# Eight gathers issued before the first scatter, into rows that are free by then

## The diff under test

The eight gathers of tiles 7 to 10 are taken out of the list behind the scatters of tiles 0 to 3 and issued in one run behind the last clear, with a wait for the first stage's last transposes and a semaphore of their own. They write to rows of `hs` instead of the ring `xg`, and the two places that read the gathered rows take them from there for these tiles. The third turn of four tiles is unrolled, since its tiles are now named one by one, and later waits on `gathered` count one turn less.

```diff
+        GATHERS_AHEAD = SLOTS + 3
+        EARLY_TILES = range(GATHERS_AHEAD, GATHERS_AHEAD + SLOTS)
+        hs_rows = [hs[:, b, j, :] for b in range(SLOTS) for j in range(ROWS)]
+        early_rows = {(t, d): hs_rows[2 * k + d] for k, t in enumerate(EARLY_TILES) for d in range(2)}
...
-            for t in range(2 * SLOTS):
+            for t in range(3 * SLOTS):
                 step(t, t // SLOTS, t % SLOTS)
-            with engine.Fori(2, TILES // SLOTS - 2) as i:
+            with engine.Fori(3, TILES // SLOTS - 2) as i:
...
+        def rows_in(t, b, d):
+
+            return early_rows[t, d] if isinstance(t, int) and t in EARLY_TILES else xg[d][b]
...
+            pool.wait_ge(hT_ready, GROUPS)
+            for (t, d), rows in early_rows.items():
+                nc.gpsimd.indirect_dma_start(
+                    out=rows, out_offset=None, in_=x,
+                    in_offset=bass.IndirectOffsetOnAxis(ap=gather_cols[:, t, d:d + 1], axis=0)).then_inc(early_in, 16)
             for t in range(TILES):
                 for d in range(2):
                     scatter(t, d)
-                    if t + GATHERS_AHEAD < TILES:
+                    if t + GATHERS_AHEAD < TILES and t + GATHERS_AHEAD not in EARLY_TILES:
                         gather(t + GATHERS_AHEAD, d)
...
-                ins = nc.scalar.activation(g[:, b, d, :], xg[d][b], ACT.Relu, bias=e_b[:, b, d:d + 1], scale=e_r[:, b, d:d + 1])
+                ins = nc.scalar.activation(g[:, b, d, :], rows_in(t, b, d), ACT.Relu, bias=e_b[:, b, d:d + 1], scale=e_r[:, b, d:d + 1])
...
-                dve.wait_ge(gathered[b], turn * 32 + 32)
+                if isinstance(t, int) and t in EARLY_TILES:
+                    dve.wait_ge(early_in, 2 * SLOTS * 16)
+                elif isinstance(t, int) and t < GATHERS_AHEAD:
+                    dve.wait_ge(gathered[b], turn * 32 + 32)
+                else:
+                    dve.wait_ge(gathered[b], turn * 32)
                 for d in range(2):
-                    ins = v.bn_stats(e_stats[:, b, d, :], xg[d][b])
+                    ins = v.bn_stats(e_stats[:, b, d, :], rows_in(t, b, d))
```

More of the change, by code:

```diff
@@ L261, in build @@
         gathered = [sem(f"gathered_{b}") for b in range(SLOTS)]
+        early_in = sem("early_in")
         cols_ready, idxT_ready = sems("cols_ready idxT_ready")
@@ L482, in _ @@
             clears(2, 8)
-            GATHERS_AHEAD = SLOTS + 3
             def gather(t, d):
```

## The program it belongs to

```python
h = relu(layernorm(x))                       # x: 50000 x 256, float32
# one GNN layer on h; 25000 edges src -> dst, dst sorted
h = (h - mean(h, 0)) * rsqrt(var(h, 0) + 1e-5) * gamma + beta
feat_in, feat_out = h @ W_in + b_in, h @ W_out + b_out
a_in  = segment_sum(feat_in[src]  * iw[:, None], dst, 50000)
a_out = segment_sum(feat_out[dst] * ow[:, None], src, 50000)
xi = concatenate((a_in, a_out), 1) @ W_x2i + b_x2i
hh = h @ W_h2h
i_i, i_n = split(xi, 2, 1);  h_i, h_n = split(hh, 2, 1)
gate, new = sigmoid(i_i + h_i), tanh(i_n + h_n)
out = x + new + gate * (h - new)
```

## Baseline

| | |
|---|---|
| median of three runs | 2354.18 us (2352.68 to 2354.53) |
| the profiled execution's own time, its span | 2355.46 us, 2353.8 us |
| busy share of the span: PE, DVE, ACT, POOL | 90%, 91%, 66%, 75% |
| scatters (L501), 392 | 618.1 us busy, 1577 ns each |
| gathers (L487), 392 | 387.8 us busy, 989 ns each |
| share of the chain of waits: DMA, POOL, issue | 50%, 39%, 9% |
| DMA queue 0 (POOL's), share of 16 engines | 52.3% |
| DMA queue 1 (SyncE's), share of 16 engines | 31.9% |

### Its profile

The page is one execution under the profiler, slowest core; times in us unless marked ns, Lnnn a source line. Parts: engine busy times, 40 slices in busy tenths (PEclk is TensorE's granted clock), DMA queues, the critical chain, the costliest instruction groups (busy, mean ns, idle before and its releaser), DMA issues.

```text
span 2353.8 us, 39575 instructions
## 1 busy us (share of the span) xinstructions
PE 2118.7 (90%) x9840; PEld 1600.4 (68%) x9840; DVE 2148.2 (91%) x7506; ACT 1546.1 (66%) x3065; POOL 1758.2 (75%) x1203
## 2 busy tenths in 40 slices
PE   3766655999999999999999999997999998999997
PEld 3555534777777777777777777775777776777775
DVE  6999985899999999999999999995999998999998
ACT  4777753666666666666666666665777765777764
POOL 3211124788888888888888888886899999999998
PEclk8655567999999999999999999998999999999999
DMA  9999999777777777777777777777898987999885
GB/s 387 416 419 420 418 403 339 128 123 124 123 124 124 124 124 123 124 123 124 123 125 123 125 123 125 123 126 136 269 293 298 302 289 253 297 304 294 294 294 181
DMA packets 141175, 517.19 MB, mean 220 GB/s; under 512 B 20248, under 2 KB 20764, under 8 KB 109968
## 3 DMA queue, kind: packets, MB, share of 16 engines
q0 software_dynamic: 90096, 257.63, 52.3%
q1 hardware_dynamic: 50976, 258.38, 31.9%
HBM read 258.94 MB, written 256.98 MB: 219 GB/s over the span
## 4 chain that ended last, share of the span: by engine, by line
DMA 50%; POOL 39%; issue 9%; DVE 2%; POOLq 1%; PE 0%; ACT 0%; SPq 0%
DMA pre_gates<-pres,rows_u 35%; DMA pre_gates<-pres 15%; POOL pres L487 9%; POOL hs L531 6%; POOL hs L536 5%; POOL g L541 5%; POOL pre_gates L501 4%; POOL M L531 3%; POOL M L536 3%; POOL merge L541 2%; POOL more_results L541 2%; DVE psum L992 1%; POOLq L500 0%; DMA pres<-in_L_gnn_b_x2i 0%; DMA pres<-pre_gates 0%
## 5 line engine op out<-in xcount | busy, mean ns | idle before, releaser
L501 POOL DMA_INDIRECT pre_gates<-pres,rows_u x392 | 618.1, 1577 | 150.1 <-issue 120.1
L487 POOL DMA_INDIRECT pres<-in_x,gather_cols x392 | 387.8, 989 | 119.6 <-DMA pre_gates<-pres,rows_u 98.7
L1115 PE MATMUL psum<-Wh_hi,gT_hi 128*128 128x512 f32 (+1 forms) x782 | 327.9, 419 | 11.7 <-DVE gT_lo L983 7.5
L1115 PE MATMUL psum<-M_hi,gT_hi 128*128 128x512 f32 x784 | 327.5, 418 | 0.1
L1116 PE MATMUL psum<-Wh_lo,gT_hi 128*128 128x512 f32 (+1 forms) x782 | 312.3, 399 | 0.0
L1117 PE MATMUL psum<-Wh_hi,gT_lo 128*128 128x512 f32 (+1 forms) x782 | 312.1, 399 | 0.0
L1117 PE MATMUL psum<-M_hi,gT_lo 128*128 128x512 f32 x784 | 312.0, 398 | 0.0
L1116 PE MATMUL psum<-M_lo,gT_hi 128*128 128x512 f32 x784 | 310.8, 396 | 0.0
L624 ACT COPY pres<-psum 128x512 f32<-128x512 f32 x196 | 115.0, 587 | 286.8 <-DVE in_lo L858 286.8
L1077 PE MATMUL psum<-ident,hs 128*128 128x128 f32 (+1 forms) x782 | 185.8, 417 | 121.1 <-ACT hs L560 120.9
L466 POOL DMA_DIRECT2D pre_gates<-pres x93 | 50.9, 547 | 286.7 <-DMA pre_gates<-pres 286.6
(11 more groups left out here) (178 smaller groups left out, 5589.1 us busy)
## 6 DMA issues: line engine op xcount, KB each, us to landing
pre_gates<-pres POOLq DMA_DIRECT2D x98, 1024.0 KB, 11.7
pres<-pre_gates SPq DMA_DIRECT2D x97, 1024.0 KB, 6.4
xs<-in_x SPq DMA_DIRECT2D x50, 512.0 KB, 8.4
out<-g SPq DMA_DIRECT2D x49, 512.0 KB, 7.1
xs<-in_x SPq DMA_DIRECT2D x24, 1024.0 KB, 9.3
pres<-in_x SPq DMA_DIRECT2D x24, 1024.0 KB, 9.1
Wx<-in_x SPq DMA_DIRECT2D x24, 512.0 KB, 9.8
out<-merge SPq DMA_DIRECT2D x24, 512.0 KB, 8.0
```

The source lines that it names most:

```text
L487: nc.gpsimd.indirect_dma_start(out=xg[d][t % SLOTS], out_offset=None, in_=x, in_offset=bass.IndirectOffsetOnAxis(ap=gather_cols[:, t, d:d ...
L501: nc.gpsimd.indirect_dma_start(out=pre, out_offset=bass.IndirectOffsetOnAxis(ap=rows_u[:, t % SLOTS, d:d + 1], axis=0), in_=pre_new[d][t % ...
L1115: mm(to, left_hi, right_hi, start=first, stop=False)
```

## Forecast, written ahead of the run

The prediction took POOL to bound the second stage from tile 4 on. Tile 4 at 417 against 420.84 us gave a 3.8 us gain, carried undiminished to a forecast of 2350.5 us, range 2345.5 to 2354.5 us.

## On the chip

Change in run time: +0.18%.

The changed kernel took 2356.4 us (median of 22 runs, 2352.47 to 2360.39) against 2352.32 us for the kernel before (22 runs of the same series, 2348.57 to 2355.16). The ratio is 1.0018, with a 95% interval of 1.0011 to 1.0024: slower by about 4.1 us, where 3.8 us faster was forecast. The profiled executions themselves stood only 1.2 us apart (2356.65 against 2355.46 us), since single executions scatter by several microseconds, mostly behind the edge stage: from the scatter in of tile 189, near the end of the edge stage, to the end of the span the ten profiled kernels of this document took between 753.5 and 758.9 us, without order. Where in the edge stage time went is therefore read from the rows, how much the whole lost from the medians.

What follows compares the result with a forecast made beforehand.

Steps and rivals of the forecast that it cites:

- Then three steps of about 7, 7 and 6 us, for the queue is shorter: First four tiles: after tile 1 at 397 us, scatters without gathers queue less, so tile 4 starts at 417 against 420.84 us.
- Tile 4 onward keeps its pace: Second stage from tile 4 to the last gathers: 6.35 us a tile stays, so the earlier gain reaches the end undiminished.
- POOL bounds the stage from tile 4 on: Second stage: POOL alternates scatters and gathers with only 0.30 us between, about 3.17 us a pair; its buffers hold other engines back.
- The gathers just fit where POOL idles: Behind the clears: eight gathers, some 10.5 us, fit POOL's 11.5 us wait; first scatter still starts near 389.7 to 390.5 us.
- The strongest way to the other side: Gathers and clears hold the transfer engines, first scatter lands 6 us late, x loads collide with tiles 4 and 5: 5 us slower.

## Looking back

### Why the prediction was wrong

**The main cause of the measured outcome.** The changed kernel is 4.1 us slower (2356.4 against 2352.32 us). Of the 4.92 us by which its profiled execution was behind at tile 189, 3.49 us arose between tile 4 and tile 189, because every gather there costs POOL (GpSimd, which makes the transfers) 15 ns more (1005 against 990 ns) in the edge stage, in which POOL never rests for longer than the 0.30 us between two transfers. The other 1.43 us were lost ahead of tile 4. With all of the change in place but the eight gathers issued at their old places, gathers took 990 ns, tile 189 started where it did before the change (1596.57 against 1596.63 us), and the ratio was 1.0002. One more semaphore alone (1.0002) and the third turn unrolled alone (0.9996) cost nothing clear of the noise, and gathers took 989 and 992 ns. That the order of POOL's transfers ahead of the steady part (430 to 1590 us) sets the pace of all that follow is shown. The moment at which tiles 0 to 4 run does not set it: with SyncE's loads held back, tile 4 started 6.7 us earlier without the change and 10.0 us earlier with it, and the gathers took 992 and 1007 ns. By what means the order does it is not shown: with the eight gathers both early and again at the old places the gathers took 992 ns in the mean but the scatters 1581 instead of 1575 ns; with them at neither place the gathers took 1002 ns; both ran at the slow 6.374 to 6.376 us a tile. The instruction, its buffers and the number of POOL's instructions ahead of tile 4 (434 in the trace) are the same in the slow changed kernel and the quick one before it. What in POOL's making of a transfer keeps such a memory stays open.

**"Then three steps of about 7, 7 and 6 us, for the queue is shorter": wrong, and the larger miss.** The prediction took tile 1 at 397 us and tile 4 at 417 us, 3.8 us earlier than before. Tile 1 came at 396.46 us, but the three steps behind it took 11.91, 8.55 and 5.35 us, together 25.8 us instead of 20, and tile 4 came at 422.27 us. Four tiles took 31.29 us without gathers and 31.18 us with them. What bounds them is the landing of each scatter in while SyncE loads 4 MB of x: the loads start when the first scatter has landed, in both kernels. With these loads held back until the scatter in of tile 4 had landed, the four tiles took 25.86 us with the gathers and 22.22 us without, so the 3.6 us that the prediction hoped for do exist, where nothing collides. In the collision, the scatter in of tile 1 was 11.13 us on its way, against 8.89 us in the kernel before: what left the queue brought no scatter forward. From 398 to 401 us POOL's queue moved no packet and SyncE's had 96.2% of the transfer engines' time; from 403 to 407 us the two had 51.4% and 54.1%. That the gathers in between are not what sets this time shows in the kernel with them both early and at the old places, where this scatter took 10.62 us. The Trainium skill says, in "DMA: Bandwidth & Descriptors", section "SWDGE vs HWDGE vs iDMA", that transfers made by GpSimd and by the hardware generator feed different queues inside each engine, and that the engine takes turns between them. The near-equal shares from 403 to 407 us agree with that. Why the scatter's packets began to move only after 401 us, when it was issued at 396.46 us, is not shown.

**"Tile 4 onward keeps its pace": wrong by 3.5 us.** The prediction took the duration of a gather as a constant of the instruction, and so this term as 0, without a reason beyond the rows before. It moved by 1.5%, and the term measured 3.49 us of loss. The only sign in the rows before was that the gather behind the first scatter took 1.04 us and later ones 0.99 us. Together with tile 4 (3.8 us earlier forecast, 1.43 us later measured, a miss of 5.3 us) this is the whole distance from the forecast at tile 189.

**"POOL bounds the stage from tile 4 on": right.** Its transfers follow one another at 0.30 us with and without the change, and 15 ns more in one of two instructions came out in the total. In a chain of 370 pairs (a gather and a scatter) without slack, 13 ns a pair is 4.8 us, of which 1.3 us came back from shorter gaps.

**"The gathers just fit where POOL idles": right for POOL, wrong for the transfers.** POOL issued the last of them at 387.01 us; the eight took 9.8 us, where the prediction reckoned "some 10.5" (its own 8 x 1.34 us are 10.7). But the wait of 11.5 us was no rest of the transfer engines, which were moving the last clears. The gathers shared them, and the first scatter, which needs the clears landed, started 14.7 us after the last clears' issue instead of 13.1 us, at 390.98 us and so behind the 389.7 to 390.5 us forecast. All four kernels with the early gathers had 14.3 to 14.7 us there, all five with the original order 13.0 to 13.1 us.

**The strongest way to the other side was named, with half its mechanism.** The prediction described gathers and clears holding the transfer engines and a first scatter landing 6 us late, with 5 us lost, and gave 7% to a loss of over 0.2%. The loss was near that size by chance: the first scatter was only 1.3 us late, and 71% of what was behind at tile 189 (3.49 of 4.92 us) came from the pace that the prediction had taken as fixed.

**What the early gathers did achieve led nowhere.** VectorE had the rows of tile 7 at 393.06 instead of 402.54 us, and it resumed 9.5 us earlier. TensorE was busy for 3.6 us more than before between 400 and 420 us and for 8.3 us less in the 20 us behind that: the compute engines ran ahead, then stopped behind scatters that had not landed, since their buffers come free only then.

### What to carry to other kernels

When an engine that issues transfers is the bound for hundreds of equal steps, treat the cost of its step as something to measure after any change of order, even far ahead: 13 ns a pair outweighed everything that was won or lost at the place of the change. Before moving work into an engine's idle time, ask what that engine is waiting for: if it is a transfer, new transfers there lengthen the wait. And before removing work from a stretch, find what its steps wait for at their ends: here that was a landing beside another queue's loads. Moving those loads shortened four tiles from 31.2 to 25.9 us, but that alone brought nothing in total, because the loads met later tiles instead. And before reading how two queues share the transfer engines from a window, place the window by what is on its way: six microseconds gave one queue 6.6%, the whole way of the same scatter 28.4%.

### What the runs showed of the hardware that was not expected

- The time that POOL takes to make an indirect transfer depends on which transfers it made before, and over more than a thousand microseconds. Means of the steady part (430 to 1590 us): gathers 989 to 992 ns and scatters 1575 to 1576 ns in all five kernels with the original order; gathers 1005 to 1007 and scatters 1573 in the three with the move; 992 and 1581 with the eight gathers both early and in place, and 1002 and 1573 with them left out. Nearly all gathers of a run have the same duration to within a few ns, except in the kernel with both, where the two directions differ (997 and 987 ns). The early gathers of the changed kernel show an effect of what was made just before: 1.01 and 0.99 us for the first two in the row, 0.95 us for the other six. The Trainium skill says in "GPSIMD Engine Reference", section "4. When to use GPSIMD", that such transfers are generated by processor cores of GpSimd, one for the read and one for the write side. Whether the time changes there, no run here shows.
- A scatter beside another queue's loads lands late because it first stands still: the scatters in of tiles 1, 2 and 3 were 11.13, 7.78 and 4.57 us on their way in the changed kernel, where a scatter in the steady part takes about 4.8 us. From 398 to 401 us POOL's queue moved no packet beside the loads, with the scatter issued at 396.46 us; once both queues moved, they had about equal shares (51.4% and 54.1% from 403 to 407 us). What holds the scatter back at first is not known.
- Fewer transfers in POOL's queue did not make a scatter land sooner: the scatter in of tile 1 took 8.4 to 8.9 us in the four kernels with the original order and the loads beside it, and 10.2 to 11.1 us in the four with the eight gathers moved, doubled or left out.
